# Edge rows of a four-layer graph kernel: one stored table in the first edge stage, a DRAM-to-DRAM copy in the second, and four outgoing tiles

## What was changed

The first edge stage has four outgoing tiles `tb` in place of two, each with a semaphore of its own, and stores each tile to `upper_rows` alone. The second stage issues, for each tile, a transfer from DRAM to DRAM that copies its 512 rows of 97 floats from `upper_rows` to the first part of the rows of `run_rows`. At its end it waits for these copies as well.

```diff
--- before.py
+++ after.py
@@ -785,7 +785,7 @@
             def st(name, w, n=2):
                 return slots(name, [P, T, w], n=n, scope=scope)
             gb, efb = st("gb", NW, U), st("efb", F, U)
-            msg, act0, tb = st("msg0_", F), st("act0_", MW), st("tb", PW)
+            msg, act0, tb = st("msg0_", F), st("act0_", MW), st("tb", PW, U)
             rec = slots("rec", [P, K3, T, 6], BF16, scope=scope)
             chosen = slots("chosen", [P, T, GE], BF16, n=2, scope=scope)
             packed = slots("packed", [6, GE], n=2, scope=scope)
@@ -797,7 +797,7 @@
             psT, psR, psC = bank[0:2], [wide(z, MW) for z in bank[2:4]], bank[4:6]
             s_g = [sem(f"a_g{s}") for s in range(U)]
             s_ef, s_kb = ([scope.sem(f"a_{n}{s}") for s in range(U)] for n in ("ef", "kb"))
-            s_tbw = [scope.sem(f"a_tbw{b}") for b in range(2)]
+            s_tbw = [scope.sem(f"a_tbw{s}") for s in range(U)]
             s_lsw, s_fw = ([scope.sem(f"a_{n}{s}") for s in range(U)] for n in ("lsw", "fw"))
             (s_stage, s_add, s_fl, s_relu, s_m1, s_cols, s_scan, s_rows, s_sum, s_cr, s_rec, s_hot, s_pack, s_packed, s_lw,
              s_tb, s_weight, s_epi, s_evar, s_estd, s_kt) = (scope.sem(f"a_{n}") for n in (
@@ -823,8 +823,7 @@
                         sp.wait_ge(s_fl, g + 1)
                         sp.dma_start(onehot[R:R + 1, bass.ds(g * GE, GE)].rearrange("o (p t) -> (o p) t", t=T), fl[s][:, :]).then_inc(s_fw[s], 16)
                         sp.wait_ge(s_tb, g + 1)
-                        sp.dma_start(cells(run_rows, g, 1, 0, PW), tb[b][:, :, :]).then_inc(s_tbw[b], 16)
-                        sp.dma_start(cells(upper_rows, g, 1, 0, PW), tb[b][:, :, :]).then_inc(s_tbw[b], 16)
+                        sp.dma_start(cells(upper_rows, g, 1, 0, PW), tb[s][:, :, :]).then_inc(s_tbw[s], 16)
 
                     def store_list(i, s):
                         g = i * U + s
@@ -837,9 +836,8 @@
                         part(store_list, i, s, 6, end)
 
                     drained(sp, body, 6)
-                    for b in range(2):
-                        sp.wait_ge(s_tbw[b], 16 * NG)
                     for s in range(U):
+                        sp.wait_ge(s_tbw[s], 16 * NT)
                         sp.wait_ge(s_fw[s], 16 * NT)
                         sp.wait_ge(s_lsw[s], 16 * NT)
                     sp.wait_ge(s_lw, 16 * NG)
@@ -870,8 +868,8 @@
                         act.wait_ge(s_sum, g + 1)
                         wait(act, s_hot, g - 1)
                         nc.scalar.copy(cr[b][:, :, :], psR[b][:, :, PW - 1:MW]).then_inc(s_cr, 1)
-                        wait(act, s_tbw[b], 32 * (i * 2 + s // 2))
-                        nc.scalar.copy(tb[b][:, :, F:2 * F], psR[b][:, :, F:2 * F]).then_inc(s_cr, 1)
+                        wait(act, s_tbw[s], 16 * i)
+                        nc.scalar.copy(tb[s][:, :, F:2 * F], psR[b][:, :, F:2 * F]).then_inc(s_cr, 1)
 
                     def unpack(i, s):
                         g, b = i * U + s, s % 2
@@ -969,7 +967,7 @@
                     def run_end_x1(i, s):
                         g, b = i * U + s, s % 2
                         dve.wait_ge(s_cr, 2 * (g + 1))
-                        nc.vector.scalar_tensor_tensor(out=tb[b][:, :, 2 * F], in0=cr[b][:, :, 0], scalar=0.0, in1=cr[b][:, :, 2], op0=ALU.is_gt, op1=ALU.mult)
+                        nc.vector.scalar_tensor_tensor(out=tb[s][:, :, 2 * F], in0=cr[b][:, :, 0], scalar=0.0, in1=cr[b][:, :, 2], op0=ALU.is_gt, op1=ALU.mult)
                         wait(dve, s_lw, 16 * (g - U + 1))
                         nc.vector.tensor_tensor(base[s][:, :], cr[b][0:1, 0, 2:3], cr[b][0:1, 0, 1:2], ALU.subtract)
                         epi.then(nc.vector.tensor_tensor(place[:, :], fl[s][:, :], cr[b][:, :, 1], ALU.mult))
@@ -977,7 +975,7 @@
                         one_hots(chosen[b], place, iota_h).then_inc(s_hot, 1)
                         dve.wait_ge(s_estd, g + 1)
                         epi.then(nc.vector.reciprocal(er[:, :], es[:, :]))
-                        nc.vector.tensor_tensor(tb[b][:, :, 0:F], ed[:, :, :], mid(er[:, :], T), ALU.mult).then_inc(s_tb, 1)
+                        nc.vector.tensor_tensor(tb[s][:, :, 0:F], ed[:, :, :], mid(er[:, :], T), ALU.mult).then_inc(s_tb, 1)
                         epi.last()
 
                     def body(i, s):
@@ -1105,6 +1103,7 @@
             s_xa, s_ls, s_oh, s_nb, s_kb, s_kp, s_x2w, s_x3w, s_rtw = (
                 [scope.sem(f"b_{n}{s}") for s in range(U)] for n in (
                     "xa", "ls", "oh", "nb", "kb", "kp", "x2w", "x3w", "rtw"))
+            s_cp = [scope.sem(f"b_cp{s}") for s in range(U)]
             s_o = [sem(f"b_o{s}") for s in range(U)]
             parent_no, parent = slots("parent_no", [P, T], scope=scope), st("parent", PW, U)
             s_pg = [sem(f"b_pg{s}") for s in range(U)]
@@ -1140,6 +1139,10 @@
                         wait(sp, s_scan3, g - U + 1)
                         sp.dma_start(kp[s][RS:XL, :], edge_keep[1:2, bass.ds(g * GE, GE)].to_broadcast([F, GE])).then_inc(s_kp[s], 16)
 
+                    def copy_upper(i, s):
+                        g = i * U + s
+                        sp.dma_start(run_rows[bass.ds(g * GE + 1, GE), 0:PW], upper_rows[bass.ds(g * GE + 1, GE), :]).then_inc(s_cp[s], 16)
+
                     def store_x2(i, s):
                         g = i * U + s
                         sp.wait_ge(s_x2, g + 1)
@@ -1175,6 +1178,7 @@
                         part(load, i, s, 0, end)
                         part(load_numbers, i, s, 0, end)
                         part(clear, i, s, 0, end)
+                        part(copy_upper, i, s, 0, end)
                         part(store_x2, i, s, 2, end)
                         part(store_rt, i, s, 3, end)
                         part(store_x3, i, s, 4, end)
@@ -1183,7 +1187,7 @@
                     drained(sp, body, 5)
                     sp.wait_ge(s_fill, 16 * NG)
                     for s in range(U):
-                        for done in (s_x2w, s_rtw, s_x3w, s_pw):
+                        for done in (s_cp, s_x2w, s_rtw, s_x3w, s_pw):
                             sp.wait_ge(done[s], 16 * NT)
 
                 @block.scalar
```

## The computation

```python
N_NODES, N_EDGES, F, K, ALPHA = 100000, 50000, 48, 10, 0.1

def L0(x, edge_feat, src, dst, eps):
    m = relu(x[src] + edge_feat)
    return (1.0 + eps[0]) * x + segment_sum(m, dst, N_NODES)

def L1(x, edge_weight, src, dst):
    f = x
    for _ in range(K):
        f = (1 - ALPHA) * segment_sum(f[src] * edge_weight[:, None], dst, N_NODES) + ALPHA * x
    return f

def L2(x, norm, weight1, weight2, bias1, bias2, src, dst, rel_type):
    h1 = relu(einsum('ni,rij->nrj', x, weight1) + bias1)
    h2 = einsum('nrj,rjo->nro', h1, weight2)
    return relu(segment_sum(h2[src, rel_type] * norm, dst, N_NODES) + bias2)

def L3(x, theta_w, theta_b, phi_w, phi_b, src, dst):
    phi_all = x @ phi_w.T + phi_b
    e = (x[dst] - x[src]) @ theta_w.T + theta_b + phi_all[src]
    out = segment_max(e, dst, N_NODES)
    return where(isneginf(out), 0.0, out)

x = layernorm(x + L0(x, ...))
x = layernorm(x + L1(x, ...))
x = layernorm(x + L2(x, ...))
x = layernorm(x + L3(x, ...))
```

## Baseline

| | before |
|---|---|
| time, median of 3 runs | 4729.2 us (4725.74 to 4730.9) |
| the profiled execution: its own time / its span | 4734.2 us / 4732.4 us |
| mean granted TensorE clock | 0.748 of full speed |
| busy: TensorE / VectorE / GpSimd / ScalarE | 2819.4 / 3041.9 / 2852.4 / 1276.0 us |
| bytes moved by DMA | 578.92 MB, 751644 packets |

### One profiled run, no edit

How to read it: one execution, slowest core, us unless ns; L and a number is a source line. 1 busy time by engine, 2 the same in 40 slices (tenths; PEclk the granted TensorE clock), 3 DMA queues, 4 the chain that set the end, 5 groups by cost and what they waited for, 6 DMA issues and landing times. The chain is left out here.

```text
span 4732.4 us, 62717 instructions
## 1 busy us (share of the span) xinstructions
PE 2819.4 (60%) x9882; PEld 1507.6 (32%) x9882; DVE 3041.9 (64%) x7896; ACT 1276.0 (27%) x3949; POOL 2852.4 (60%) x2768
## 2 busy tenths in 40 slices
PE   4710002676765999999999948563222201996564
PEld 2500001333332666666666512111111100333332
DVE  8989997888885777777777657532333235664333
ACT  0023332232222444444444312111000011442111
POOL 4657763555552577777677756475556631665776
PEclk9955556878886999999999879776555555996555
DMA  3157777999998666699999968522444333332111
GB/s 79 16 151 213 214 217 159 175 172 171 168 172 144 159 169 167 165 152 164 162 170 161 135 152 207 124 66 55 52 47 47 40 65 93 70 73 44 37 38 26
DMA packets 751644, 578.92 MB, mean 122 GB/s; under 512 B 497075, under 2 KB 660092, under 8 KB 746564
## 3 DMA queue, kind: packets, MB, share of 16 engines
q1 hardware_dynamic: 593672, 429.40, 36.6%
q0 software_dynamic: 97280, 106.57, 21.2%
q10 hardware_dynamic: 60612, 42.15, 4.6%
HBM read 282.82 MB, written 301.55 MB: 123 GB/s over the span
## 5 line engine op out<-in xcount | busy, mean ns | idle before, releaser
L273 POOL DMA_INDIRECT gb<-nodes,ib x400 | 387.0, 968 | 381.8 <-ACT ib L852 273.1
L491 POOL DMA_INDIRECT xdst<-in_x,dstc x400 | 459.8, 1149 | 232.3 <-issue 141.3
L1259 POOL DMA_INDIRECT out<-xob,ob x400 | 445.2, 1113 | 237.7 <-DVE xob L1373 134.3
L262 PE MATMUL bank<-ident,act 128*99 128x128 f32 x400 | 81.7, 338 | 734.5 <-DVE act L996 734.2
L273 POOL DMA_INDIRECT parent<-upper_rows,ib x400 | 393.3, 983 | 194.1 <-issue 121.7
L293 PE MATMUL bank<-chosen,rec 128*6 128x512 bf16 x1200 | 357.4, 461 | 0.9 <-DVE chosen L280 0.9
L273 POOL DMA_INDIRECT cgb<-layer,ib x160 | 175.1, 1094 | 253.3 <-ACT ib L2151 206.8
L1295 PE MATMUL bank<-hm,w 128*112 128x512 f32 x600 | 303.4, 645 | 0.0
L262 PEld LDWEIGHTS bank<-ident,act 128*99 128x99 f32 x400 | 59.3, 203 | 747.4 <-issue 747.3
L267 PE MATMUL bank<-ident,scan 99*128 99x99 f32 (+2 forms) x1120 | 199.7, 308 | 142.6 <-DVE scan L1964 101.5
L1312 PE MATMUL bank<-bxT,w 121*128 121x512 f32 x600 | 275.7, 595 | 11.6 <-ACT bxT L1205 11.6
(11 more groups left out here) (296 smaller groups left out, 7222.8 us busy)
## 6 DMA issues: line engine op xcount, KB each, us to landing
nodes<-wt SPq DMA_DIRECT2D x40, 1286.2 KB
edges<-gb ACTq DMA_DIRECT2D x100, 194.0 KB
run_rows<-tb SPq DMA_DIRECT2D x100, 194.0 KB
upper_rows<-tb SPq DMA_DIRECT2D x100, 194.0 KB
xa<-upper_rows SPq DMA_DIRECT2D x100, 194.0 KB
parent_rows<-parent SPq DMA_DIRECT2D x100, 194.0 KB
kb<-edge_keep SPq DMA_DIRECT2D x100, 192.0 KB
lsb<-edges SPq DMA_DIRECT2D x200, 96.0 KB
```

What stands on the lines that cost most here:

```text
L262: last = nc.tensor.transpose(slot(dst_ps[0:w, :], t), rows_sb[:, t, c0:c0 + w], ident[:, :])
L273: yield nc.gpsimd.indirect_dma_start(out=dst[s][:, t, 0:width], out_offset=None, in_=table, in_offset=bass.IndirectOffsetOnAxis(ap=ib[s][: ...
L491: nc.gpsimd.indirect_dma_start(out=xdst[:, k * F:(k + 1) * F], out_offset=None, in_=a["x"], in_offset=bass.IndirectOffsetOnAxis(ap=dstc[:, ...
L1259: nc.gpsimd.indirect_dma_start(out=out, out_offset=bass.IndirectOffsetOnAxis(ap=ob[s][:, t:t + 1], axis=0), in_=xo[s][:, t, :], in_offset= ...
```

## Measured

Change in run time: +0.73%.

| | before | after |
|---|---|---|
| time, median of 8 runs | 4730.31 us (4725.74 to 4737.21) | 4764.89 us (4759.66 to 4775.04) |
| ratio, 95% interval | | 1.0073 [1.0062, 1.0084] |
| the profiled execution: its own time / its span | 4734.2 / 4732.4 us | 4757.95 / 4756.1 us |
| mean granted TensorE clock | 0.748 | 0.737 |
| packets, bytes moved by DMA | 751644, 578.92 MB | 751644, 578.92 MB |

The changed kernel is slower by 0.73%, 34.6 us by the medians. The number of packets and of bytes is unchanged: the change moves work and removes none. What it alters is the stage in which the packets go, and their source.

The account below looks back on a forecast made before the run. The prediction took transfers to bound the first stage, then VectorE once one store left, and TensorE to be busy throughout the second. Its sum was 4729 - 65 + 10 = 4674 us, range 4640 to 4735.

Parts of the forecast that it names:

- That transfers bind the first stage, mostly through two outgoing buffers, and that the store that leaves frees it.: First edge stage: transfers bind its 7.0 us tile, mostly through two outgoing buffers; without one store 5.5 to 5.7 us.
- That VectorE then limits it at 6.4 us a tile, which saves 65 us.: First edge stage: VectorE limits a tile at 6.4 us (5.9 busy, 0.5 gaps), saving 0.65 us a tile, 65 us.
- That the copy takes 1.5 to 2 us of engine time a tile.: Second stage: the 194 KB copy takes 1.5 to 2 us of engine time a tile and fits early.
- That late in the second stage the copy queues with the rest and costs 0.1 us a tile, 10 us in all.: Second stage, late part: the copy queues with other transfers; 0.1 us a tile allowed, 10 us more.
- That the strongest way to end slower: Late second stage: small copy pieces make it transfer-bound, 1.5 us a tile, 150 us, about 4814 us; slower's chance 0.12.

## Afterwards

### Why the prediction was wrong

The forecast was 4674 us, 55 us faster; the kernel took 4764.9 us, 35 us slower. The main cause: the DRAM-to-DRAM copy of 512 pieces of 388 bytes a tile meets the late part of the second stage, where the DMA share already stood at 1.00, because the gather of parent rows reads one and the same row in all its padded lanes (nearly 60 of the 100 tiles) and its packets take four times as long. The second stage grew by 67.7 us. Added alone to the kernel before, the copy cost 44 us (ratio 1.0087); in 32 large pieces to a contiguous table it cost 13 us; and with the padded lanes spread over the table the changed kernel was 14 us faster than the kernel before (ratio 0.9970), with a second stage as long as without a copy (1231.8 against 1232.1 us). The 35 us and the 67.7 us were measured on one chip, called the first here; the 44, 13 and 14 us and the two lengths of the second stage behind them on two other chips, where the kernel before took 4686 and 4687 us.

- **That transfers bind the first stage, mostly through two outgoing buffers, and that the store that leaves frees it.** The stage did gain: the DMA share fell from 1.12 to 0.81 and the stage from 728.7 to 683.4 us. That transfers held it fits, since ScalarE's wait for a free outgoing tile, 192.9 us in 600, was gone. Whether the store or the buffers did it was not separated on the first chip. On another, four tiles with both stores gave 1.0001; but there that wait was only 28.1 us with two tiles, so that run had little to show.
- **That VectorE then limits it at 6.4 us a tile, which saves 65 us.** Right in kind, off in size. (7.0 less 6.4 us is 0.6 us a tile, and 0.65 was used.) A tile takes 6.8 us: VectorE is busy 6.0 us, and the gaps between its dependent instructions come to 0.8 us where 0.5 had been assumed. From 7.0 to 6.8 us is worth about 25 us, so this term was some 40 us too large. The stage gained 45 us all the same, because about 20, the difference, came in its first and last tiles, which the sum did not have; that the term was no further off is luck.
- **That the copy takes 1.5 to 2 us of engine time a tile.** Near: 1.2 us early in the stage, where the engines had room, and there it cost nothing (653 matmuls in 200 us against 656).
- **That late in the second stage the copy queues with the rest and costs 0.1 us a tile, 10 us in all.** This is the step that failed. The DMA share of 1.00 in the late stretch had been read, and TensorE's 199 busy microseconds of 200 had been taken to mean that it wouldn't matter; what had filled the share was not asked. With the copy, TensorE's waits for the loads of `lsb` from 2150 to 2650 us went from 2.1 to 28.8 us, and in 2100 to 2300 us it did 576 matmuls in place of 641: 1.3 us a late tile, and 67.7 us in the stage where 10 had been allowed.
- The price of a late tile can be taken apart. 3800 matmuls in 100 tiles are 38 a tile, so 641 and 576 in 200 us are 11.9 and 13.2 us a tile. TensorE's idle time is 13.2 us in 200, or 0.9 us a tile. The mean matmul grew from 199.3/641 = 0.311 us to 186.8/576 = 0.324 us while the granted clock fell from 0.91 to 0.85, which is 0.5 us a tile. Together 1.4 us, near the 1.3 that are missing. That the clock fell because TensorE paused is what the rows suggest, since it is 0.93 or 0.94 in the 200 us stretches of this stage with TensorE busy 200 of 200 us, but it wasn't tested by itself.
- **That the strongest way to end slower** was the copy pushing the late part into being bound by transfers at 1.5 us a tile. This is the one that came. It had been priced over 100 tiles, at 150 us, and slower had been given a chance of 0.12. At 1.3 us a tile the 67.7 us are those of about 52 tiles, near the number of padded tiles.

What stays open: why the first chip paid more for the copy than the others, and gained more from the store. In its first stage the DMA share with two stores was 1.12 to 1.13 at 170 GB/s, that of the others 1.08 to 1.11 at 176 to 178, so its transfers were somewhat slower; that is a reading, not a test. What the changed kernel takes on the others wasn't measured. It stays open too what part of the copy's price is its small pieces and what part its destination in strided rows.

### What to carry to other kernels

A stage whose busiest engine shows 100% can still stand at the edge of its transfers: before moving packets into it, read the DMA share stretch by stretch, and take a share near 1 as a warning by itself. Waits of one or two microseconds on loads say that the slack is used up, but their absence doesn't say that there is room: on one of the two other chips the late stretch, without a copy, had a share of 0.94, no wait for `lsb` and no issue of it over 0.6 us, and on the other the copy cost 44 us. When the share rises while packets and bytes stay the same, ask which queue's packets became slow and what they address; padding that points every lane at one row is such a cause, and cheap to mend. A copy from DRAM to DRAM in rows of a few hundred bytes can cost far more than its bytes (44 us here, against 13 in large pieces); a second store from where the data already is may be the cheaper of the two. Here leaving it out gained 45 us on the first chip, where the second stage lost 68, and 20 us on the others, where the copy cost 44.

### What the runs showed of the hardware

- With a gather whose 512 lanes all name one row of 388 bytes, the packets of GpSimd's queue took about four times as long as with different rows: 0.35 us each late in the second stage of the kernel before against 0.09 early, and over all runs the queue's share was 42 to 47% against 12 to 14%, at 19 to 22 packets a microsecond. On one chip, without a copy, this time cost nothing (ratio 1.0001 with the rows spread); beside the copy the second stage took 1231.8 us with the rows spread and 1278.6 without.
- The copy of 194 KB in 512 pieces, added to a stage whose late part had a DMA share of 0.94 to 1.00, cost 44 us for 100 copies, and 13 us in 32 pieces to a contiguous table. Early in the stage, where the share without it was 0.64 to 0.66, it cost nothing.
- The share of a queue is no measure of its packets alone: ScalarE's store of 194 KB a tile went from 21.5% to 11.7% of the engines, with 800 packets more, when SyncE's second store left the stage and two outgoing tiles were added.
- The same kernel took 4730 us on one chip and 4686 and 4687 us on two others. With two stores and two outgoing tiles its first stage ran at 7.0 us a tile on the first, where ScalarE waited 192.9 us in 600 for outgoing tiles, and at 6.8 us on another, where it waited 28.1.
